# The norm of the feed-forward's block: one scalar_tensor_tensor becomes two tensor_tensor operations

## The edit

The instruction that subtracts the mean and multiplies by the root in one pass becomes a subtraction and a multiplication, with the mean and the root broadcast along the features. The second reads what the first has written, so it waits for a new semaphore, `center_f`.

```diff
@@ names of the semaphores @@
             "eps_f",
+            "center_f",
             "norm_f",
@@ VectorE, att_vector(st) @@
                     dve.wait_ge(s["powed"], st + 3)
                     if b >= 2:
                         dve.wait_ge(s["late3"], late_number(st - 2))
-                    dve.scalar_tensor_tensor(XHB[b % 2], XSB[b % 3], meanvar[:, b % 3, 0:1],
-                                             rn[:, st % 2, 2 * HEADS:2 * HEADS + 1].to_broadcast([P, P]),
-                                             ALU.subtract, ALU.mult).then_inc(s["norm_f"], 1)
+                    dve.tensor_tensor(XHB[b % 2], XSB[b % 3], meanvar[:, b % 3, 0:1].to_broadcast([P, P]), ALU.subtract)\
+                       .then_inc(s["center_f"], 1)
+                    dve.wait_ge(s["center_f"], b + 1)
+                    dve.tensor_tensor(XHB[b % 2], XHB[b % 2], rn[:, st % 2, 2 * HEADS:2 * HEADS + 1].to_broadcast([P, P]),
+                                      ALU.mult).then_inc(s["norm_f"], 1)
```

## The computation

```python
def ffn_layer(x, g, bln, W1, b1, W2, b2):
    mu = x.mean(-1, keepdims=True)
    var = ((x - mu) ** 2).mean(-1, keepdims=True)
    xn = (x - mu) / jnp.sqrt(var + 1e-05) * g + bln
    hg = xn @ W1 + b1
    a, gate = jnp.split(hg, 2, -1)
    return a * jax.nn.gelu(gate, approximate=False) @ W2 + b2
```

## Where the time went without the edit

| | before |
|---|---|
| time, median of 3 runs | 2015.47 us (1995.96 to 2256.91) |
| profiled execution, its own time | 1987.97 us |
| its span on the slowest core | 1986.1 us |
| spans of the 8 cores | 1972.7 to 1986.1 us |
| TensorE (matmul) busy | 1889.0 us, 95% |
| VectorE busy | 1652.1 us, 83% |
| ScalarE busy | 1395.6 us, 70% |
| GpSimd busy | 1301.7 us, 66% |
| norm, line 1217 | 96 instructions, 46.0 us in all, median 0.260, longest 1.990 us |
| multiply of the softmax rows, line 784 | 96 instructions, median 1.904 us |

### Its profile

One profiled execution on the slowest core, in us unless ns is written; L12 is line 12 of the kernel. 1 busy time (PEld: TensorE's weight loads), 2 busy tenths in 40 slices (PEclk: granted clock), 3 DMA queues, 4 the chain that ended last, 5 costly groups with the idle time before them and its releaser, 6 DMA issues.

```text
span 1986.1 us, 66809 instructions; the slowest of 8 cores (1972.7 to 1986.1 us)
## 1 busy us (share of the span) xinstructions
PE 1889.0 (95%) x28175; PEld 1176.8 (59%) x28194; DVE 1652.1 (83%) x2313; ACT 1395.6 (70%) x2198; POOL 1301.7 (66%) x604
## 2 busy tenths in 40 slices
PE   7788999999999999999999999999999998779989
PEld 4445666666666666666666666666666655524444
DVE  5799989999899998999999999999999994477613
ACT  1355778888788888888888888888888776315543
POOL 1598777787778877777878778777787771201200
PEclk8799999999999999999999999999999999979989
DMA  3023343333433334333334333343333333251110
GB/s 103 8 60 86 78 114 79 79 94 78 119 78 82 85 82 101 98 80 75 93 82 120 76 75 88 77 125 78 72 78 78 75 70 69 62 109 55 55 44 5
DMA packets 101872, 157.17 MB, mean 79 GB/s; under 512 B 51309, under 2 KB 68406, under 8 KB 101182
## 3 DMA queue, kind: packets, MB, share of 16 engines
q1 hardware_dynamic: 100282, 151.73, 31.6%
q10 hardware_dynamic: 1296, 1.18, 0.4%
HBM read 44.37 MB, written 3.03 MB: 24 GB/s over the span
## 4 chain that ended last, share of the span: by engine, by line
PE 81%; issue 5%; DVE 5%; POOL 4%; DMA 3%; SPq 1%; ACT 1%; ACTq 0%; DVEq 0%; POOLq 0%
PE D L1661 16%; PE D L1624 8%; PE D L1687 8%; PE D L1617 7%; PE D L1644 6%; PE D L1594 6%; PE D L1673 4%; PE D L1512 4%; PE D L1525 4%; PE D L1561 3%; POOL rn L780 3%; PE D L1837 2%; PE D L1812 2%; PE D L1447 2%; PE D L1792 1%
## 5 line engine op out<-in xcount | busy, mean ns | idle before, releaser
L780 POOL TENSOR_TENSOR rn<-ss,mhalf 128x33 f32<-128x33 f32 (+2 forms) x102 | 552.5, 5416 | 161.2 <-DVE ss L1158 150.2
L933 ACT ACTIVATE VBUF<-D 128x512 f32<-128x512 f32 x384 | 228.7, 598 | 270.9 <-PE D L1661 256.1
L1661 PE MATMUL D<-WB,XN 128*64 128x512 f32 x1536 | 375.0, 609 | 0.3 <-ACT VBUF L933 0.3
L880 ACT ACT_TABLE_LOAD x187 | 239.9, 1283 | 4.2 <-PEq L2009 0.7
L784 POOL TENSOR_TENSOR hh<-hh,rr 128x1024 f32<-128x1024 f32 x96 | 182.9, 1905 | 86.1 <-DVE rr L1211 86.0
L1274 DVE TENSOR_TENSOR TOK<-D,wA 128x1024 f32<-128x1024 f32 x192 | 232.8, 1212 | 0.0
L1156 DVE TENSOR_REDUCE ss<-TOK 128x32 f32<-128x2048 f32 x96 | 218.5, 2276 | 0.0
L788 POOL TENSOR_TENSOR XC<-XC,TOK 128x1024 f32<-128x1024 f32 x64 | 151.9, 2373 | 85.9 <-DVE TOK L1274 85.9
L1644 PEld LDWEIGHTS D<-kTb,qTb 64*32 64x32 f32 x12288 | 147.9, 105 | 90.0 <-issue 81.1
L1624 PE MATMUL D<-WB,XN 128*128 128x512 f32 x384 | 186.0, 607 | 5.7 <-DVE XL L1195 5.5
L1687 PE MATMUL D<-VBUF,PTb 128*32 128x128 f32 x6144 | 188.8, 275 | 0.0
(11 more groups left out here) (238 smaller groups left out, 3765.4 us busy)
## 6 DMA issues: line engine op xcount, KB each, us to landing
VBUF<-VBUF SPq DMA_DIRECT2D x756, 128.0 KB
TAB<-tabs_dram SPq DMA_DIRECT2D x96, 128.0 KB
FUSE<-watt_dram SPq DMA_DIRECT2D x24, 256.0 KB, 3.3
WB<-watt_dram SPq DMA_DIRECT2D x12, 512.0 KB, 4.5
hh<-XL SPq DMA_DIRECT2D x64, 32.0 KB
WB<-ew_dram SPq DMA_DIRECT2D x1, 2048.0 KB
VBUF<-ew_dram SPq DMA_DIRECT2D x1, 2048.0 KB
w<-W_dram SPq DMA_DIRECT2D x6, 341.0 KB, 4.8
```

The source lines that it names most:

```text
L780: pool.tensor_tensor(rn[:, st % 2, lo:hi], ss[:, st % 2, lo:hi], mhalf[:, lo:hi], ALU.pow).then_inc(s["powed"], 1)
L880: act.add_instruction(mybir.InstLoadActFuncSet(name=nc.get_next_instruction_name(), ins=[], outs=[], act_func_set_id=TABLE_SETS[name]))
L933: act.activation(VW[g % 2][:, x, b * CH:(b + 1) * CH], PB[6 + b], ACT.Copy).then_inc(s["v_copied"], 1)
L1661: m = pe.matmul(PB[6 + b][64 * h:64 * h + 64, :], blk_cols(XN, n, 0, 64 * x, 64), WVO[l % 2][:, h, 4 * b:4 * b + 4, :], start=True, stop=True)
```

## Timing with the edit

The kernel now needs 4.0% more time.

| | before | after |
|---|---|---|
| time, median | 2015.47 us (3 runs); 2096.09 us with a fourth run of 2176.70 us | 2085.82 us (2083.86 to 2256.36, 4 runs) |
| ratio to before | | 1.0396, 95% interval 1.0275 to 1.0517 |
| profiled execution, its own time | 1987.97 us | 2086.87 us |
| its span on the slowest core | 1986.1 us | 2085.0 us |
| median span of the cores of each die | 1982.2 and 1979.0 us | 2062.2 and 2071.5 us |

The change makes the kernel 4% slower. The ratio leaves out executions in which the cores of a die took longer at a lower granted TensorE clock; that is why it isn't the quotient of the medians.

The account below looks back on a forecast made before the run. VectorE with GpSimd, instead of TensorE, was to set the pace in every attention step. 84 x (17.40 - 16.43) = 81 us plus 12 x 0.30 = 4 us, on the profiled 1988 us, gave 2075 us, range 2010 to 2110.

Parts of the forecast that it names:

- the two instructions exclude each other: Attention stage: the norm and GpSimd's multiply of the softmax rows block each other; norm 1.98 us instead of 0.26.
- the second operation waits the multiply out: Norm in the attention stage: GpSimd's multiply takes the port before the second operation, which must wait until it ends.
- rotation starts 1.3 us later: After the norm, VectorE's rotation of the next queries was to start 1.3 us later, exceeding 0.83 us of idle time.
- a step becomes 17.40 us: Attention stage, norm to norm: 17.10 us from the stage's last steps plus 0.30 for the second operation, against 16.43.
- The sum of 85 us: Attention stage: 81 us from 84 steps lengthened from 16.43 to 17.40 us, plus 4 us from 12 steps.
- otherwise 0.30 us would vanish in the 0.83 us of idle time: Rival, norm: tensor_tensor isn't held by the multiply, the 12 long norms go, about 1985 us; chance of within 2% 0.22.

## Looking back

### Why the prediction came close on the time and was wrong on which operation waits

The main cause: GpSimd's multiply of the softmax rows (1.90 us) and the norm exclude each other, and with two operations the loop settles in the order in which the multiply starts first. A norm operation then takes 1.98 instead of 0.23 us in nearly every step, and a step 17.42 instead of 16.43 us. With GpSimd's multiply made to wait for the norm and nothing else changed, the two-operation kernel took 0.9957 of before (0.9923 to 0.9992); without that wait, 1.0396. The kernel before knows both orders too: in its profiled execution 28 norms are held on core 1 and 9 to 12 on the other seven, and from the first norm to the last core 1 takes 1544.16 us, the others 1529.78 to 1536.19.

- That the two instructions exclude each other: right. The subtraction, which reads nothing that it could be waiting for, takes 1.98 us where the multiply starts 0.07 us ahead of it, and 0.23 us where it doesn't. The Trainium skill, page "SBUF — State Buffer", section "Who interferes with whom", says that a VectorE instruction with two inputs in SBUF contends with a GpSimd instruction that reads SBUF, and that the first to start decides. The trace agrees for this multiply, by these numbers; the trace shows who waits, not the port itself.
- That the second operation waits the multiply out, because the multiply starts in the gap between the two: the step that failed. It happened in 13 of 96 steps (0.23 and 1.95 us, at 225 us for one). In 80 the first was held and the second took 0.29 us. In a fast step of the kernel before, VectorE waits for ScalarE's GELU (0.32 and 0.16 us), and the reciprocal starts as the root ends:

```profile
1280.34 5.67 POOL L780 TENSOR_TENSOR rn<-ss,mhalf 128x33 f32<-128x33 f32 x1 [1.67 <-DVE ss L1158]
...
1280.59 0.35 DVE L1264 SCALAR_TENSOR_TENSOR hh<-D,fvec,hh 85x128 f32<-85x128 f32 x1 [0.32 <-ACT hh L917]
1281.10 0.61 DVE L1264 SCALAR_TENSOR_TENSOR hh<-D,fvec,hh 128x128 f32<-128x128 f32 x2 [0.16 <-ACT hh L917]
...
1286.02 0.25 DVE L1211 RECIPROCAL rr<-rs 128x16 f32<-128x16 f32 x1
```

In the kernel after the change VectorE is late and no longer waits there, so its reciprocal is done before the root:

```profile
1289.63 0.86 DVE L1267 SCALAR_TENSOR_TENSOR hh<-D,fvec,hh 85x128 f32<-85x128 f32 x3
...
1294.80 0.25 DVE L1212 RECIPROCAL rr<-rs 128x16 f32<-128x16 f32 x1
```

The root's end, at 1295.47 us, then releases the multiply and the norm together, and the multiply, on GpSimd itself, starts 0.07 us sooner. The order keeps itself up, but for single steps.
- That rotation starts 1.3 us later, more than the 0.83 us of idle time ahead of it holds: mis-sized. From the start of the norm to the start of rotation it is 2.23 us in after and 1.09 before, 1.14 later; and the 0.83 us lie within the 1.09, so they are not to be set against the delay once more.
- That a step becomes 17.40 us, read from the last steps of the kernel before (17.10, with its single norm held) plus 0.30 for the second operation: right, 17.42. Those last steps already were the order into which the new kernel falls. Nor does the price hang on the step that failed: after the second operation was held, at 545.54 and at 580.93 us, the next step came 17.32 and 17.33 us later.
- The sum of 85 us on the profiled 1988 us, 2075 in all: 98.9 measured (1987.97 to 2086.87). The price of the stage was right. On core 2, the slowest of before, it takes 1532.74 us from the first norm to the last before and 1618.72 after, 86.0 more, and the whole span rises by 78.0 (1986.1 to 2064.1). What the sum didn't have is that another core ends last: core 6 of after ends 20.9 us behind core 2, 5.9 of them ahead of the first norm, 8.5 between the norms and 6.4 behind the last. From 165 to 250 us cores 6 and 7 of after had a mean granted clock of 0.81, between TensorE's two levels of 1.2 and 2.4 GHz, the other six 0.96 to 0.98; the four steps of core 6 from 206.33 to 283.51 us are together 7.5 us longer than 4 x 17.42. That the clock is the cause was not tried. The total came close in part by luck: the profiled 1987.97 us is shorter than every other execution of before (1995.70 us at the least), and on the 2006 us that the ratio stands on, the mean of 2015.47 and 1995.96, 1.0396 is 79 us.
- That otherwise 0.30 us would vanish in the 0.83 us of idle time, at about 1985 us: this way didn't come, since tensor_tensor is held as well. Its premise is right only while the norm starts first. With an instruction of 0.29 us and one SBUF input put behind the single-instruction norm the kernel was 2.98% slower (1.76 to 4.20), with 66 of 96 norms held instead of 12; with GpSimd's multiply waiting for the norm, the same instruction measured 0.9997 of before, and the idle time took it in.

### What to carry to other kernels

When two engines exclude each other, ask which starts first, and what decides it: here 0.07 us of start order is worth 1.7 us. If a slow step delays just the engine that then loses again, the loop has two paces that it can stay in, and a small piece of work can decide which; look for steps of the slow pace already in the trace, since their length is the forecast. A semaphore can fix the order: the wait on GpSimd gave back the 4% with no work taken away.

### What was not expected of the hardware

- Behind a late load a kernel ran faster. With an instruction of 0.29 us put behind the single-instruction norm, VectorE waited 0.81 us for a load at 535 us; the loop went from 17.41 to 16.37 us a step, and stayed so for 24 steps. It was seen once, and no run delays a load to try it.
- Not every GpSimd instruction that reads SBUF excludes VectorE. In the kernel after the change the root runs from 1289.80 for 5.67 us, with both inputs in SBUF, and in that time VectorE's operations with two SBUF inputs take 1.21 us, no longer than those of the same shape in the rotation, of whose inputs one lies in PSUM (1.22 us):

```profile
1290.41 1.21 DVE L1168 TENSOR_TENSOR XC<-XC,rn 128x1024 f32<-128x1024 f32 x1
...
1291.54 1.21 DVE L1171 TENSOR_TENSOR XC<-XC,rn 128x1024 f32<-128x1024 f32 x1
...
1289.80 5.67 POOL L781 TENSOR_TENSOR rn<-ss,mhalf 128x33 f32<-128x33 f32 x1 [1.69 <-DVE ss L1159]
```

Here the measurement differs from the rule of the Trainium skill's page "SBUF — State Buffer", section "Who interferes with whom", and decides: the multiply, 1024 elements a partition in 1.90 us, held a norm; the root, 33 elements in 5.67 us, held nothing of 1024. Why, no run here tells.
